# Dealing projection ticks and norm pieces to pairs of tiles by estimated engine time

**Profiler page.** The page is one execution under the profiler, slowest core; times in us unless marked ns, Lnnn a source line. Parts: engine busy times, 40 slices in busy tenths (PEclk is TensorE's granted clock), DMA queues, the critical chain, the costliest instruction groups (busy, mean ns, idle before and its releaser), DMA issues.

```text
span 2131.5 us, 37152 instructions; the slowest of 8 cores (2123.9 to 2131.5 us)
## 1 busy us (share of the span) xinstructions
PE 1981.6 (93%) x13344; PEld 907.7 (43%) x13344; DVE 778.4 (37%) x1332; ACT 867.6 (41%) x1205; POOL 283.3 (13%) x270
## 2 busy tenths in 40 slices
PE   4899999998888999999889999999999999999999
PEld 2444443443444444343334444444444444444444
DVE  3345637445576563633546111121111212111111
ACT  1466676776635667688744111111111111111110
POOL 5121203112122120332222000000000000000000
PEclk9999999999999999999999999999999999999999
DMA  9611202102112120162963310202002030110201
GB/s 191 114 31 46 92 15 70 61 11 70 61 46 95 40 92 11 61 129 42 184 132 83 105 50 1 99 1 75 25 26 74 1 99 1 51 48 6 85 1 50
DMA packets 48128, 131.81 MB, mean 62 GB/s; under 512 B 5328, under 2 KB 5584, under 8 KB 47952
## 3 DMA queue, kind: packets, MB, share of 16 engines
q1 hardware_dynamic: 32688, 101.80, 14.5%
q0 software_dynamic: 15264, 27.62, 8.4%
HBM read 115.07 MB, written 41.94 MB: 74 GB/s over the span
## 4 chain that ended last, share of the span: by engine, by line
PE 83%; issue 5%; ACT 4%; DVE 4%; DMA 2%; POOL 1%; ACTq 0%; DVEq 0%; SPq 0%; POOLq 0%
PE p L387 18%; PE s L537 16%; PE p L558 16%; PE s L543 16%; PE s L467 6%; PE p L490 5%; PE p L495 4%; ACT pb L855 3%; DMA wv_s<-wv 1%; DVE small L571 1%; PE p L450 1%; PE p L522 1%; DVE pb L737 1%; DVE yb L633 1%; PE p L429 0%
## 5 line engine op out<-in xcount | busy, mean ns | idle before, releaser
L855 ACT ACTIVATE pb<-s,small 128x1024 bf16<-128x1024 f32 (+3 forms) x640 | 594.4, 985 | 233.3 <-PE s L467 232.4
L537 PE MATMUL s<-z2t,fw 128*128 128x512 bf16 x1536 | 364.4, 380 | 9.6 <-ACT z2t L863 9.6
L543 PE MATMUL s<-z2t,fw 128*128 128x512 bf16 x1536 | 362.9, 379 | 0.0
L558 PE MATMUL p<-fw,hb 128*128 128x512 bf16 x1536 | 336.2, 379 | 0.0
L873 ACT ACTIVATE sg<-s 128x512 f32<-128x512 f32 x192 | 114.8, 598 | 539.1 <-PE s L537 539.0
L763 DVE TENSOR_TENSOR hb<-sg,s 128x512 bf16<-128x512 f32 x192 | 132.1, 688 | 526.8 <-PE s L543 506.3
L490 PE MATMUL p<-pb,vb 128*64 128x512 bf16 (+3 forms) x1280 | 227.6, 353 | 34.7 <-DVE pb L737 21.6
L537 PEld LDWEIGHTS s<-z2t,fw 128*128 128x128 bf16 x1536 | 149.4, 98 | 192.0 <-issue 15.0
L467 PE MATMUL s<-qb,kb 64*128 64x512 bf16 (+3 forms) x1280 | 192.0, 352 | 39.0 <-ACT pb L855 33.6
L543 PEld LDWEIGHTS s<-z2t,fw 128*128 128x128 bf16 x1536 | 150.3, 98 | 181.4 <-issue 0.3
L558 PEld LDWEIGHTS p<-fw,hb 128*128 128x128 bf16 x1536 | 149.4, 98 | 176.3
(11 more groups left out here) (66 smaller groups left out, 1337.7 us busy)
## 6 DMA issues: line engine op xcount, KB each, us to landing
xr<-x SPq DMA_DIRECT2D x67, 512.0 KB, 3.8
x<-xr SPq DMA_DIRECT2D x32, 512.0 KB, 3.0
o<-xr SPq DMA_DIRECT2D x32, 512.0 KB, 3.7
xin<-x SPq DMA_DIRECT2D x29, 512.0 KB, 3.8
z<-z2b SPq DMA_DIRECT2D x32, 256.0 KB, 2.3
zi<-z SPq DMA_DIRECT2D x32, 256.0 KB, 2.9
fw<-wg POOLq DMA_DIRECT2D x24, 256.0 KB, 14.6
fw<-wu POOLq DMA_DIRECT2D x24, 256.0 KB, 15.9
```

Source lines behind the costliest of these rows:

```text
L537: last = pe.matmul(gbank[hc % 2], wg[hc][:, 128 * dc:128 * dc + 128], z2t[c % 2][:, dc, :], start=(dc == 0), stop=(dc == 7))
L543: last = pe.matmul(ubank[hc % 2], wu[hc][:, 128 * dc:128 * dc + 128], z2t[c % 2][:, dc, :], start=(dc == 0), stop=(dc == 7))
L558: last = pe.matmul(dbank[j % 2][:], hb[hc][:, 128 * t:128 * t + 128], wd[hc][:, 512 * half:512 * half + 512], start=(hc == 0), stop=(hc == ...
L855: a.activation(pb[step % NPB][:, :, 0:w], spair[step % 2][:, :, 0:w], ACT.Exp, bias=bias[g % 2][:, pr:pr + 1], scale=0.125).then_inc(S.ex, 1)
```

**Timings so far.**

- time, median of 3 runs (lowest to highest): 2135.43 us (2133.66 to 2135.96)
- time of the profiled execution: 2133.14 us
- its span on the slowest core: 2131.5 us
- TensorE busy: 1981.6 us, 93%
- VectorE, ScalarE, GpSimd busy: 778.4, 867.6, 283.3 us
- chain that ended last: TensorE 83%, issue 5%, ScalarE 4%, VectorE 4%

**Task.**

```python
def layernorm(x, eps=1e-5):
    return (x - mean(x)) / sqrt(var(x) + eps)

def attn(x):                                   # x is the normed input
    q, k, v = x @ Wq, x @ Wk, x @ Wv           # 16 heads of 64
    p = softmax(causal(q @ k.T / 8))
    y = x + (p @ v).heads_joined() @ Wo
    return (y - mean(y)) * rsqrt(var(y) + 1e-3) * gamma + beta

def ffn(x):
    return (silu(x @ wg.T / 127) * (x @ wu.T / 127)) @ wd.T / 127

x = x + attn(layernorm(x))
x = x + ffn(layernorm(x))
```

**Patch.** The fixed tables go. `rooms` gives each duo the ticks by which an estimate of ScalarE's time for it (`2 * w / 960 + 0.1`) exceeds TensorE's (`3 * w / 2400 + 0.24`), and spreads the remainder; `deal` goes through the duos in order, keeps one-tick jobs apart from long ones, moves an output projection behind another long job where it would come too soon, and picks a bank for each group by which was freed earlier (`BANK`, `PRIOR`) in place of alternating. `plan_norms` then cuts the norm work into pieces (`PIECE`: t and u statistics of the input, o its normed copy, a and x the second norm, e and f the statistics of the third, z its result), keeps an account of VectorE's spare time, and gives each duo the pieces that fit or are due. VectorE runs a duo's pieces behind its projection evacuations; ScalarE's roots come in the same duo or one later; the stores and loads on SyncE follow the pieces. The first input tile of chunk 1 is normed during the start. `XDMA` is 0, so beta is added by GpSimd in both kernels.

```diff
+PIECE = {"t": 0.7, "u": 0.9, "o": 0.8, "a": 1.35, "x": 1.3, "e": 0.7, "f": 0.9, "z": 0.8}
...
-def portions(g):
...
-    for m in range(0, len(steps), 2):
-        room = -(-left * (steps[m] + steps[m + 1]) // every)
...
+def fixed(g, m):
+    s = TILE_OF[first_step(g) + 2 * m:first_step(g) + 2 * m + 2]
+    w = sum(width(g, tau)[0] for _, _, tau in s)
+    return 3 * w / 2400 + 0.24, 2 * w / 960 + 0.1
+def rooms(g, total):
+    duos = [fixed(g, m) for m in range(4 * ntiles(g))]
+    base = [max(0.0, a - p) / 0.2133 for p, a in duos]
+    if g == NCH - 1:
+        base[-6:] = [0.0] * 6
+    if sum(base) >= total:
+        return [b * total / sum(base) for b in base]
+    return [b + (total - sum(base)) * (p + 0.5) / sum(q + 0.5 for q, _ in duos)
+            for b, (p, _) in zip(base, duos)]
+def deal():
...
+
+    def begin(key):
+        b = min((b for b in (0, 1) if b != at_work[0]), key=lambda b: since[b])
+        bank[key], prior[key], held[b] = b, held[b], key
+        return b
+
+    def end(key):
+        ends.append(key)
+        since[bank[key]] = len(ends)
+
...
+        room = rooms(g, sum(TICKS[k] for k, _ in items))
+        longs, shorts, pos, todo, out[g] = [], [], 0, 0.0, []
+        for k, i in items:
+            if TICKS[k] == 1:
+                shorts.append((k, i, 0 if k == "b" else len(longs)))
+            else:
+                longs.append((k, i))
+        through = soon = 0
+        for m in range(len(room)):
+            todo = min(todo, 3.0) + room[m]
+            duo, fresh, last = [], 99, sum(room[m + 1:]) < 0.5
+            while through < len(longs) and (todo >= 0.99 or last):
+                k, i = longs[through]
+                if k == "w" and i % 2 == 0 and pos == 0 and (
+                        any(x[0] == "b" for x in shorts) if i == 0 else m < soon):
+                    other = [x for x in longs[through:] if x[0] != "w"]
+                    if not other:
+                        break
+                    longs.remove(other[0])
+                    longs.insert(through, other[0])
+                k, i = longs[through]
+                if pos == 0:
+                    at_work[0] = begin((g, k, i))
+                take = min(TICKS[k] - pos, TICKS[k] if last else int(todo + 0.01))
+                duo.append((k, i, pos, pos + take))
+                pos, todo, fresh = pos + take, todo - take, fresh + take
+                if pos == TICKS[k]:
+                    end((g, k, i))
+                    through, pos, at_work[0], fresh = through + 1, 0, None, 0
+                    if k == "w" and i % 2:
+                        soon = m + (2 if ntiles(g) == 4 or room[m] < 5 else 3)
...
+    return out, bank, prior, ends
...
+def plan_norms():
...
+    for duo in range(NDUO):
+        g = TILE_OF[2 * duo][0]
+        m = duo - first_step(g) // 2
+        light = ntiles(g) == 4
+        p, a = fixed(g, m)
+        p += 0.2133 * sum(hi - lo for _, _, lo, hi in PORTIONS[g][m])
+        spare = min(spare, 0.3) + max(p, a)
+        for t in (2 * duo - 2, 2 * duo - 1):
+            if t >= 0 and TILE_OF[t][2] >= 4 * (TILE_OF[t][0] % 4):
+                spare -= 0.4
+        if m % (ntiles(g) // 2) == 1 % (ntiles(g) // 2):
+            spare -= 0.7
+        for kind, i in ended(g, m):
+            if not on_act(g, kind):
+                spare -= {"w": 1.7, "nk": 1.5, "s": 0.2}.get(kind, 0.7)
+        lag = 0 if light else 1
+        moved = True
+        while moved:
+            moved = False
...
+            for name, t, when, due in sorted(jobs, key=lambda j: j[3]):
+                if when > duo or (spare < 0.6 * PIECE[name] and due > duo):
+                    continue
+                spare -= PIECE[name]
+                pieces[duo].append((name, t))
+                chain = "m" if name in "tuo" else "n"
+                stage[chain, t] = stage.get((chain, t), 0) + 1
+                if name == "a":
+                    e = min(max(over[t // 4 + 1, "w", 2 * (t % 4) + 1] + lag, duo), NDUO - 1)
+                    roots[e].append(("a", t))
+                    ready[chain, t] = e + 1
+                elif name in "uf":
+                    e = min(duo + lag, NDUO - 1)
+                    roots[e].append((name, t))
+                    ready[chain, t] = e + 1 if e < NDUO - 1 else e
+                elif name == "o":
+                    firsts.pop(0)
+                    load = duo + (1 if light else 3)
+                elif name == "z":
+                    seconds.remove(t)
+                moved = True
+                break
...
+    return pieces, roots
...
-                f = GROUP_NO[g, kind, i]
-                if lo == 0 and f > 2:
-                    emptied(f - 2)
-                bank = fbank[f % 2]
+                if lo == 0 and PRIOR[g, kind, i]:
+                    emptied(GROUP_NO[PRIOR[g, kind, i]])
+                bank = fbank[BANK[g, kind, i]]
...
+            def piece(name, t):
+                c, i = divmod(t, 4)
+                if name in ("t", "u"):
+                    stats1(c, i, 0 if name == "t" else 1)
+                elif name == "o":
+                    z_of(c, i)
+                elif name == "a":
+                    ln3_a(t)
+                elif name == "x":
+                    ln3_x(t)
+                elif name in ("e", "f"):
+                    ln2_s(t, 0 if name == "e" else 1)
+                elif name == "z":
+                    ln2_z(t)
...
+                    for name, t in PIECES[m]:
+                        piece(name, t)
...
+            def root(name, t):
+                if name == "a":
+                    r3_of(t)
+                elif name == "f":
+                    r2_of(t)
+                else:
+                    r1_of(t // 4, t % 4)
...
+                    for name, t in ROOTS[m]:
+                        root(name, t)
...
+                    for name, t in PIECES[first_step(g) // 2 + m]:
+                        if name == "x":
+                            store_x1(t)
+                        elif name == "z":
+                            store_z2(t)
+                        elif name == "o":
+                            load_x(t + 1)
...
```

More of the change, by code:

```diff
@@ L26 @@
 NPB = 4
+XDMA = 0
 FILL = [(x[:-1], int(x[-1])) for x in """q4 q5 q6 q7 b0 k4 nq1 k5 b1 k6 b2 k7 b3 v4 nk1 v5 s1 v6 b4 v7 b5
@@ L53 @@
 TAIL_ACT = {5: "f0", 8: "g0 f1", 11: "g1 f2", 14: "g2 f3", 17: "g3"}
-SEMS = """d_cf d_gb d_cb d_ce d_xin d_xr0 d_xr1 d_xr2 d_x1s0 d_x1s1 d_x1s2 d_z2s d_wo d_zi0 d_zi1
+SEMS = """d_cf d_gb d_cb d_ce d_xin d_xr0 d_xr1 d_xr2 d_x1s0 d_x1s1 d_x1s2 d_z2s d_xb d_wo d_zi0 d_zi1
 d_wd0 d_wd1 d_wd2 d_xf0 d_xf1 d_xf2 d_o0 d_o1 d_o2 ex sc av mk anc sln inv fmm fed fea sq bnd st1
@@ L124, in order @@
     return [y for x in rest for y in [x] + at.get(x, [])]
-def ticks(g, kind, i):
-    return TICKS[kind] if here(g, kind, i) else min(2, TICKS[kind])
-def portions(g):
[L136 to L141, removed]
-    for m in range(0, len(steps), 2):
-        room = -(-left * (steps[m] + steps[m + 1]) // every)
[L144 to L156, removed]
@@ L159 @@
-PORTIONS = {g: portions(g) for g in range(-1, NCH + 1)}
+def fixed(g, m):
[11 more added lines that the diff above has]
+            for b, (p, _) in zip(base, duos)]
@@ new lines, in deal @@
+def deal():
+    out, bank, prior, ends = {}, {}, {}, []
+    held, since, at_work = [None, None], [0, 0], [None]
+    def begin(key):
[5 more added lines that the diff above has]
+        since[bank[key]] = len(ends)
+    for g in range(-1, NCH + 1):
+        items = [(k, i) for k, i in order(g) if here(g, k, i)]
+        if g < 0 or g == NCH:
+            for k, i in items:
+                begin((g, k, i))
+                end((g, k, i))
+            out[g] = [[(k, i, 0, TICKS[k]) for k, i in items]]
+            continue
+        room = rooms(g, sum(TICKS[k] for k, _ in items))
+        longs, shorts, pos, todo, out[g] = [], [], 0, 0.0, []
+        for k, i in items:
+            if TICKS[k] == 1:
[22 more added lines that the diff above has]
+                if pos == TICKS[k]:
+                    end((g, k, i))
+                    through, pos, at_work[0], fresh = through + 1, 0, None, 0
+                    if k == "w" and i % 2:
+                        soon = m + (2 if ntiles(g) == 4 or room[m] < 5 else 3)
+            for _ in range(2 if ntiles(g) == 4 or last else 1):
+                ready = [x for x in shorts if x[2] <= through and (x[0] != "b" or m >= (1 if ntiles(g) == 4 else 2))]
+                if ready and (pos == 0 or fresh >= 4 or ntiles(g) == 4 or last):
+                    x = min(ready, key=lambda x: (x[0] == "b", x[2]))
+                    shorts.remove(x)
+                    begin((g, x[0], x[1]))
+                    end((g, x[0], x[1]))
+                    duo.append((x[0], x[1], 0, 1))
+                    todo -= 1
+            out[g].append(duo)
+        assert through == len(longs) and not shorts, (g, through, shorts)
+    return out, bank, prior, ends
@@ L162, in ended @@
```

(105 more changed lines are left out.)

**After the run.** Slower: a run takes 1.1% more time than it did.

The changed kernel takes 2163.67 us (median of 6 runs); the kernel before, on the same chip, 2136.64 us. Both medians take in executions that fell in a slower state with a lower clock on some cores (2382.84 and 2396.71 us of the changed kernel, 2247.2 us of the kernel before), which the ratio leaves out: it is 1.0108, with a 95% interval from 1.0073 to 1.0144, so the change is slower by about 23 us. Three of the other executions of the changed kernel took 2155.27 to 2156.40 us; the profiled one took 2170.94 us.

A forecast was written before the change was run, and what follows sets the result against it. It took TensorE's own work plus its waits for inputs to bound the attention part. Gains of 34 + 4 - 8 + 3 = 33 us gave 2102 us, between 2068 and 2142; faster 0.68, within 0.2% 0.1, slower 0.22.

The forecast's parts named there:

- The price of new waits: Attention part: 8 us taken off the gain for new waits behind pieces of VectorE's norm work.
- The halving of three waits: Attention part: TensorE's waits for exponentials, masked tiles and head copies fall by about half, 34 of 68.1 us.
- TensorE's waits bound the attention part: Attention part: TensorE's own work plus its waits for inputs, 81.1 us listed, set the end; feed-forward starts after it.
- The two waits for a projection bank that had not been emptied: Attention part: TensorE's waits of 8.3 and 4.7 us for an unemptied bank fall by a third, 4 of 13.0 us.
- The way to the other side: Attention part: pieces ahead of masks and head copies; half of 64 copies cost 1.3 us, 42 against 27 gained: 2150 us.
- Fewer bubbles: Attention part: fewer gaps in TensorE's work may give back some 3 us lost to a lower granted clock.

**Why the prediction was wrong.**

The main cause of the loss is three stalls in which an engine that works in order stood at an operation whose input was not there, and held up work that TensorE needed: two where VectorE, ahead of masks in its order, waited 8.9 and 8.7 us for GpSimd's addition of beta, which stood behind a square of k that could not run yet (chunks 1 and 5 of the attention part's 8), and one where VectorE and ScalarE waited for an input tile's load and statistics (chunk 0). They stopped TensorE for 6.82, 6.82 and 7.72 us, 21.4 us together, and the granted clock was at its lower level, half, for 10.2, 6.8 and 10.2 us around them (core 5). With GpSimd's additions moved ahead of the squares that waited, and nothing else, the kernel took 2135.23 us (ratio to before 1.0002); with two more input buffers alone, so that a load could start earlier, 2145.67 us (1.0057); with both 2128.21 us (0.9965, interval 0.9950 to 0.9980). The changed kernel itself had 1.0108. Both causes together are worth 1.43%, some 30 us, more than the whole loss.

Two steps of the prediction failed. The price of new waits, 8 us, turned the sign. The halving of three waits would have left the time some 26 us above the forecast even without the stalls: 2128.21 us where 2102 had been forecast.

Point by point:

- *TensorE's waits bound the attention part, and the feed-forward part only follows.* Right: the feed-forward part and its lead-in took 1042.6 us before and 1042.7 us after (median of the cores), and the loss and the gain lie in the chunks of the attention part.
- *The waits for exponentials, masks and head copies, 68.1 us, would halve.* For exponentials (32.9 to 16.2 us, core 5) and head copies (12.8 to 5.3 us) yes. The masks went the other way, 22.4 to 46.9 us, so the three together came to 68.4 us: nothing gained where 34 were forecast. With all three stalls taken out they came to 54.9 us, 13 us less than before, since the masks still took 29.8 us. Chunks 2, 3, 6 and 7, where no stall of this size arose, are shorter by 5.3, 2.4, 3.7 and 3.4 us, together 14.8 us; that is what the change brought there, and less than half of the 33 us that had been forecast.
- *The two waits for a projection bank that had not been emptied would fall from 13.0 by a third.* Right, and by more: the one behind VectorE's evacuation of the output projection went (4.7 us to none), and that behind ScalarE's copy of v fell from 8.3 to 5.4 us. A third one, which the forecast left out, grew: behind ScalarE's copy of k from 4.1 to 11.6 us, 7.7 us of it the stall in chunk 0.
- *New waits behind the pieces would cost 8 us.* This is the step that turned the gain into a loss; the 8 us came from no row. The way to the other side had named the mechanism (a piece in VectorE's order that waits for a root or for beta), but priced it as 1.3 us at each of 32 head copies, and the waits for head copies fell. It came as three waits of 6.8 to 7.7 us at masks and at a bank, so it is in part luck that the 2150 us of that way lie near the measured time. The two behind beta could have been found in the new order, by walking one chunk of it as GpSimd runs it: the one-tick jobs are released by a count of long jobs, so other long jobs can pass them, and GpSimd's squares of k wait for such a tick.
- *Fewer bubbles would give back 3 us of clock.* The opposite: chunks 0, 1 and 5 had a granted clock of 1.00 before and 0.92, 0.96 and 0.97 after. For nearly the same number of products TensorE was busy 63.8, 105.6 and 105.6 us before and 67.7, 108.3 and 107.1 us after, 8 us more together.
- *The range, 2068 to 2142 us.* It was too narrow above for a rewrite of the whole order, in which a stall can return in each chunk of the same shape: the chunk with eight key tiles occurs twice, and so did the 6.82 us. Without the stalls the time, 2128.21 us, would have been inside it.

That the change itself made the wait for beta was shown from the other side too: with the one norm tick that the square of k in question waits for dealt three pairs of tiles sooner in chunks 1 and 5, and GpSimd's order left as it was, both chunks fell from 127 and 128 to 118.8 and 120.4 us (time 2141.96 us, ratio 1.0029). What stays open: chunks 0, 1 and 5 remain some 4 to 5 us longer than before even with both causes taken away (75.7, 119.1 and 120.2 us against 71.0, 115.4 and 115.2), in waits of up to 3.3 us that were not taken apart, and why masks still wait longer than before was not shown. Adding beta by DMA was not tried; its issue would stand at the same place in GpSimd's order.

**What to carry to other kernels.**

When work is dealt anew by the load of two or three engines, walk the program order of every engine that takes part, also of the idle one: GpSimd was busy for 13% of the span, and a 2.3 us addition on it, ready 11.5 us before it ran, stopped TensorE. An estimate of engine time places work; it does not see an operation that cannot start, so give each job its latest-ready input as a date, put an addition that others wait for ahead of one that itself waits, and let a root or a statistics piece come only when its load has had time to land. In a trace, look for the longest single wait of each line before the sums: 6.8 in place of 4.2 us for masks told more than 47 in place of 22.

**What the runs showed of the hardware that was not expected.**

The load of a 512 KB input tile took 7.5 us when it was issued at 74.2 us, with weights still coming in over GpSimd's queue, and 3.2 us for the next tile, issued at 85.2 us. Core 5 after, by the time of issue (tiles, queue, operation, count, KB, us to landing):

```profile
xin<-x SPq DMA_DIRECT2D x1, 512.0 KB, 7.5
...
xin<-x SPq DMA_DIRECT2D x1, 512.0 KB, 3.2
```

From 74.2 to 81.7 us the DMA engines were busy for 0.85 of the time, at 171 GB/s; in the 3.2 us of the second load for 0.51, at 164 GB/s. No run took the weights away, so that they are the reason is not shown. The median of 3.5 us that the page of the profile gives for this load does not hold for this early one, and the longest stall of chunk 0 began with it.
